# Other places for the residual add, the weighting and the normalization of two batches in the last cross-attention of a decoder kernel

## What was changed

`add(1)` moves from behind `quantize_y` of batch 0 to step 15, and `rstd(5, 1)` on ScalarE into the loop at step 15. `normalize(5, 0)` moves from behind step 15 to step 12, and `weighted(1)` from step 12 to step 13. `normalize(5, 1)` stands ahead of `weighted(2)` now.

```diff
-        WEIGHTED_AT = (None, None, 1, 0)
...
     def scalar_e(act, rstd, d_tail):
...
                 if t == 3 and b:
                     invert_sums(b - 1)
-                if t == 3 and b == 2:
-                    rstd(5, 0)
-            rstd(5, 1)
+                if t == 3 and b >= 2:
+                    rstd(5, b - 2)
             invert_sums(B - 1)
             quantized_out(act, 0)
             silu(act, 0)
...
     def vector_e(dve, link, stats, normalize, add_to_stream, d_tail):
...
                 shift(n)
                 d_tail(n)
-                if t == WEIGHTED_AT[b]:
+                if t == 1 and b >= 2:
                     weighted(b - 2)
-                if t == 3 and b == 2:
-                    add(0)
-            normalize(5, 0)
+                if t == 3 and b >= 2:
+                    add(b - 2)
+                if t == 0 and b == 3:
+                    normalize(5, 0)
             quantize_y(dve, link, 0)
-            add(1)
+            normalize(5, 1)
             weighted(B - 2)
-            normalize(5, 1)
             quantize_y(dve, link, 1)
             weighted(B - 1)
             hidden(dve, link, 0, None)
```

## What the kernel has to compute

```python
# ... layer 0, and the attention of layer 1
x = x + _L1_xattn_ref(_layernorm(x), ctx_1024, mask, Wq, bq, Wkv, bkv, Wout, bout, 16)   # 16 heads of 8
x = x + _L1_ffn_ref(_layernorm(x), w_gate, w_up, w_down)

# in _L1_xattn_ref
scores = einsum('bhid,bhjd->bhij', q, k) * scale
attn = softmax(scores)
out = einsum('bhij,bhjd->bhid', attn, v) @ Wout + bout

# in _L1_ffn_ref: blocks of 16 values quantized to FP4 and back, then matmuls
h = silu(fp4_linear(x, w_gate)) * fp4_linear(x, w_up)
return fp4_linear(h, w_down)
```

## Where the time went without the edit

| what | before |
|---|---|
| median of 3 runs | 1221.26 us (1218.99 to 1228.28) |
| the profiled execution, its own time | 1221.26 us |
| its span | 1219.5 us |
| TensorE busy | 1113.1 us (91%) |
| VectorE busy | 880.7 us (72%) |
| ScalarE busy | 884.6 us (73%) |
| GpSimd busy | 586.6 us (48%) |
| TensorE busy, 1134.0 to 1150.0 us | 10.32 of 16.00 us |
| VectorE busy, 1134.0 to 1150.0 us | 15.28 of 16.00 us |

### Its profile

One profiled execution on the slowest core, in us unless ns is written; L12 is line 12 of the kernel. 1 busy time (PEld: TensorE's weight loads), 2 busy tenths in 40 slices (PEclk: granted clock), 3 DMA queues, 4 the chain that ended last, 5 costly groups with the idle time before them and its releaser, 6 DMA issues.

```text
span 1219.5 us, 17146 instructions
## 1 busy us (share of the span) xinstructions
PE 1113.1 (91%) x6131; PEld 578.4 (47%) x6131; DVE 880.7 (72%) x1728; ACT 884.6 (73%) x1163; POOL 586.6 (48%) x426
## 2 busy tenths in 40 slices
PE   6999999999999999997888888889998799999757
PEld 3444444444444444432333232267776576665446
DVE  5776767766777667766888989635754967676997
ACT  2999999999989998994566767755554666675422
POOL 1877777777767777597345545103331100000123
PEclk9999999999999999996889999899998999999879
DMA  7200000000000000020000000000001000000000
GB/s 171 75 1 1 1 1 1 1 1 1 1 1 1 1 2 1 1 70 1 19 1 1 1 1 1 2 1 1 1 1 65 1 1 1 1 1 1 1 10 26
DMA packets 25695, 14.24 MB, mean 12 GB/s; under 512 B 14622, under 2 KB 24588, under 8 KB 25484
## 3 DMA queue, kind: packets, MB, share of 16 engines
q1 hardware_dynamic: 25612, 13.15, 4.0%
HBM read 12.09 MB, written 1.05 MB: 11 GB/s over the span
## 4 chain that ended last, share of the span: by engine, by line
PE 34%; POOL 31%; issue 18%; DVE 15%; ACT 2%; POOLq 0%; DMA 0%; DVEq 0%; ACTq 0%
DVE ARENA L1177 6%; POOL ARENA L2806 6%; POOL ARENA L2804 6%; POOL ARENA L2800 6%; PE PS L1048 5%; POOL WQ L2817 3%; POOL ARENA L2830 3%; PE PS L918 3%; PE PS L1432 2%; PE PS L1022 2%; PE PS L1456 2%; PE PS L1423 2%; PE PS L850 2%; PE PS L866 2%; POOL WQ L2819 2%
## 5 line engine op out<-in xcount | busy, mean ns | idle before, releaser
L2656 DVE TENSOR_SCALAR ARENA<-PS,ARENA 128x512 f32<-128x512 f32 x256 | 171.6, 743 | 50.2 <-PE PS L2290 49.7
L1177 DVE TENSOR_REDUCE ARENA<-PS 128x1 f32<-128x512 f32 x256 | 161.2, 685 | 29.8 <-PE PS L866 29.3
L1093 ACT ACTIVATE ARENA<-PS 128x1024 f32<-128x1024 f32 x128 | 128.8, 1026 | 55.9 <-PE PS L904 55.8
L2474 ACT ACTIVATE ARENA<-ARENA 128x2048 f32<-128x2048 f32 x64 | 122.0, 1912 | 48.0 <-DVE ARENA L2656 47.4
L2290 PE MATMUL PS<-ARENA 64*128 64x512 f32 x512 | 137.5, 635 | 0.0
L2481 ACT ACTIVATE ARENA<-ARENA,consts_sb 128x2048 f32<-128x2048 f32 x64 | 124.8, 1997 | 0.4
L2300 PE MATMUL PS<-ARENA 128*64 128x512 f32 x512 | 119.7, 610 | 1.8 <-issue 1.8
L2487 ACT ACTIVATE ARENA<-ARENA 128x2048 f32<-128x2048 f32 x64 | 118.5, 1900 | 0.0
L1358 POOL TENSOR_TENSOR ARENA<-ARENA 128x512 f32<-128x512 f32 x32 | 40.7, 1272 | 120.8 <-DVE ARENA L1316 120.3
L2632 DVE TENSOR_SCALAR ARENA<-PS 128x512 f32<-128x512 f32 x32 | 22.1, 692 | 96.3 <-PE PS L2265 96.2
L2813 POOL TENSOR_SCALAR WQ<-ARENA,consts_sb 128x512 bf16<-128x512 f32 x32 | 22.2, 695 | 141.9 <-DVE ARENA L2632 141.9
(11 more groups left out here) (315 smaller groups left out, 2543.3 us busy)
## 6 DMA issues: line engine op xcount, KB each, us to landing
ARENA<-in_window_bias_dram SPq DMA_DIRECT2D x1, 1536.0 KB, 6.9
WKVG<-in_L_attn_W_in_dram SPq DMA_DIRECT2D x3, 384.0 KB, 6.2
X<-in_x_dram SPq DMA_DIRECT2D x4, 256.0 KB, 4.1
W<-in_L_ffn_w_dram SPq DMA_DIRECT2D x1, 1024.0 KB
out_dram<-X SPq DMA_DIRECT2D x4, 256.0 KB, 2.3
BV<-in_L_attn_b_in_dram SPq DMA_DIRECT2D x1, 512.0 KB, 6.7
Wout<-in_L_attn_W_out_dram SPq DMA_DIRECT2D x1, 512.0 KB, 5.0
WQ<-in_L_attn_wq_dram SPq DMA_DIRECT2D x1, 512.0 KB, 3.4
```

What stands on the lines that cost most here:

```text
L1093: act.activation(PT[m % PT_SLOTS], bank(("cP", m)), ACT.Exp, scale=0.5).then_inc(sem("c_exp"), 1)
L1177: dve.tensor_reduce(NMX[:, w % 2, t, h:h + 1], bank(("cS", n, j)), AX.X, ALU.max, negate=True).then_inc(sem("c_max"), 1)
L2474: act.activation(chunk(u, half), chunk(u, half), ACT.Sqrt).then_inc(sem("rooted"), 1)
L2656: dve.tensor_scalar(D[:, u % 2, kt, hd, :], bank(("S", u, c)), K2[:, u % 2, kt, hd:hd + 1], 1e-30, ALU.add, ALU.max).then_inc(sem("guarded ...
```

## Forecast, written ahead of the run

The prediction took VectorE to bound the kernel where the change acts. With 0 for ScalarE's removed wait and 0.9 to 1.0 us of new waiting at batch 1's add, +1.0 us in all, it forecast 1222.2 us, range 1217.5 to 1227.

## On the chip

The kernel now needs 0.51% more time.

With the change the kernel takes 1230.45 us (median of 10 runs, 1224.46 to 1234.99), against 1224.67 us for the kernel before in the same sessions (10 runs, 1218.84 to 1230.21). The ratio is 1.0051, with a 95% interval of 1.0026 to 1.0077: slower by about 6 us. The profiled execution with the change took 1226.11 us, its span is 1224.3 us.

The account below looks back on a forecast made before the run.

Parts of the forecast that it names:

- VectorE bounds the kernel here: Three stretches from 1127.00 to 1149.00 us: VectorE busy 7.05 of 7.50, 6.56 of 6.90, 7.29 of 7.60 us.
- slip by 0.37 us: At step 13's shift: normalization (1.11 us) replaces weighting (0.74 us) ahead of it; batch 1's projection then ends at 1135.33 us.
- the add of batch 1 waits 0.9 to 1.0 us: VectorE, shifts done about 1134.45 us, waits for batch 1's projection, formerly covered by quantization; everything later comes +1.0 us.
- ScalarE's wait of 4.87 us for the statistics: ScalarE's wait for batch 1's statistics goes, but first silu ends 1147.56 us, VectorE reads it at 1148.97 us: priced 0.
- the sum: The forecast's total: 0 for ScalarE's wait, and +1.0 us in all from VectorE's wait at batch 1's add.
- the other side: Early quantized batch and ScalarE's 4.87 us wait gate the gate-and-up matmuls: up to 4 us off, 1218 us; faster by over 1%: 0.03.
- Slower by less than 1%: Whole kernel: +1.0 us, 1222.2 us; chances 0.93 within 1%, 0.04 slower by over 1%.

## Afterwards

### Why the prediction was wrong

The main cause of the slowdown is a bank of PSUM, the memory that takes TensorE's results, that is held longer. The change moves VectorE's weighting of batch 1 from step 12 to step 13 and puts the 1.11 us normalization ahead of it. The transposes of step 11 need the bank that this weighting reads. TensorE stood idle ahead of them for 3.04 us in place of 0.62 us, the granted clock fell to its 1.2 GHz level for some 6.8 us, and VectorE then waited 2.01 us for scores and 3.76 us for the projection of batch 1. With another bank given to those transposes, and nothing else of the change undone, the idle time and the clock's fall were gone, and the stretch from the residual add of batch 0 to the first hidden step went from 30.12 to 25.98 us, against 23.76 us before: 4.14 of 6.36 us are the bank's, in one trace of each kernel. The other 2.22 us are a wait of 0.98 us at the add of batch 1 and one of 1.38 us for the first gate-and-up matmuls, 2.36 us together, so nearly all of it.

Point by point:

- The prediction said that VectorE bounds the kernel here, and that the change adds no instruction. This is true of the kernel before: VectorE was busy 7.05 of 7.50 us there, and its instruction count is 1728 in both traces. But that bound held only as long as TensorE kept ahead, and the change ended that.
- It said that exponentials, transposes and the projection of batch 1 slip by 0.37 us, because a normalization of 1.11 us takes the place of a weighting of 0.74 us. This is the step that failed. It followed the data (the weighting feeds the projection, the shift feeds the exponential) and not the bank that the weighting frees. Measured from the add of batch 0, the transposes of step 11 started at 1129.39 - 1125.21 = 4.18 us before and at 1130.06 - 1123.46 = 6.60 us after, 2.42 us later. The projection started at 8.59 us before and at 1137.30 - 1123.46 = 13.84 us after, 5.25 us later. The 2.83 us between the two are nearly all the slower clock: the five groups of matmuls in between took 0.46, 0.89, 0.25, 0.83 and 0.54 us longer, 2.97 us in all. With the bank free, the projection started at 1132.61 - 1123.65 = 8.96 us, 0.37 us later than before: the predicted slip is real once the bank is out of the way.
- It said that the add of batch 1 waits 0.9 to 1.0 us, because the quantization no longer covers the projection. The mechanism is right, and with the bank free the wait was 0.98 us. In the changed kernel the lost cover met a projection 5 us late instead, and the wait was 3.76 us. With the add put back behind the quantization it was 0. The two parts of the change make each other worse: the weighting alone cost 2.17 us, everything but the weighting 2.85 us, both together 6.36 us, 1.34 us over the sum.
- It said that ScalarE's wait of 4.87 us for the statistics is off the path, and priced it at 0. The wait shrank to 1.90 us, and that brought nothing. But a wait for the first gate-and-up matmuls came up, which the sum had at 0; the other side, that these matmuls come up to 4 us earlier, did not happen either. Counted from the add of batch 0 they started at 18.87 us before, at 20.84 us with the bank free and at 25.72 us with the whole change. They need ScalarE's copy, which stands behind the inverted sums of batch 3, and these may overwrite the sums of batch 2 only when VectorE has used them in the weighting of batch 2. The change puts the normalization of batch 1 (1.11 us) ahead of that use. ScalarE then waited 5.24 us for it, where before it waited 0.16 us, and VectorE waited 0.65 us for the matmuls, and 1.38 us with the bank free. The two kernels without this order have 0 and 0.17 us there, the four with it 0.64 to 1.38 us; no run changed this order alone, so it is read from the traces and not shown by a run. The clock has a part in it too: the first eight of these matmuls took 4.30 us in the changed kernel and 5.03 us with the bank free, and that difference of 0.73 us is the one between the two waits. These rows of ScalarE show the wait before, and in the changed kernel the wait, the inversion, the copy and the silu:

```profile
1142.25 0.60 ACT L1834 ACTIVATE ARENA<-PS 128x512 f32<-128x512 f32 x1 [0.16 <-DVE ARENA L1879]
```

```profile
1147.35 0.60 ACT L1833 ACTIVATE ARENA<-PS 128x512 f32<-128x512 f32 x1 [5.24 <-DVE ARENA L1877]
1147.98 0.63 ACT L1835 ACTIVATE ARENA<-ARENA 128x512 f32<-128x512 f32 x1
1148.51 0.57 ACT L1855 COPY ARENA<-PS 128x512 f32<-128x512 f32 x1
...
1151.40 0.76 ACT L2035 ACTIVATE ARENA<-PS 128x704 f32<-128x704 f32 x1 [1.02 <-PE PS L1983]
```

- The forecast was 1222.2 us, range 1217.5 to 1227. Slower by less than 1% held, but mostly for a cause that the forecast did not have, so that much was luck; the size did not hold. It was +1.0 us for a measured ratio of 1.0051 (1.0026 to 1.0077), about +6 us, and the median of 1230.45 us lies outside the range. The forecast also took the centre of its range from three runs with a median of 1221.26 us, where ten runs of the same kernel had 1224.67 us: 3.41 of the 8.25 us between forecast and median come from that, the rest from the size of the effect.

Two sentences of the Trainium skill bear on this. Its page "Perfetto Trace Analysis", section "Matmuls" under "Optimizing Tensor Performance", wants independent matmul groups to rotate through PSUM banks so that the evacuation of one overlaps the matmuls of the next; the traces agree and show the other side of it, since a rotation works only as long as the bank that comes round has been read (0.15 us from the end of the weighting to the first transpose, before and after). Its page "TensorE: Matmul & The Clock Gate", Part 1, section "What's actually happening", says that the throttled state is the default and that activity releases it; the trace agrees, with the clock at 0.50 up to 1136 us in the changed kernel although TensorE had been busy since 1130.06 us.

### What to carry to other kernels

Before moving an instruction that reads a PSUM bank or any other rotating buffer, look up who writes that buffer next, as well as who needs the result: here the next writer mattered by 4 us and the consumer by 0.4 us. The name that a profile gives for a wait can be that of an instruction that only ended at the same moment; if it is not an input of the waiting one, look for the buffer. An instruction that stands behind a long, independent block has that block as cover for whatever it waits for, and moving it forward gives the cover up without filling anything where the engine has no idle time.

### What the runs showed of the hardware

- A short stop of TensorE cost more than itself. An idle time of 3.04 us was followed by some 6 us at the 1.2 GHz level, in which the matmuls took 2.97 us longer; the stop itself had made them 2.42 us late.
- The clock also fell when the stop ahead of the transposes of step 11 was 2.02 us (score matmuls of 1.92 in place of 1.02 us behind it). It did not with 0.62 us there, nor with 1.01 us ahead of those of step 13 with the bank free. The length of the stop does not decide alone: with the bank free, and with the weighting of batch 1 put back at step 12, TensorE stood idle for 2.83 us after the transposes of steps 14 and 15, the clock stayed at 1.00, and the weighted values behind it took 1.06 us, as at full clock. The row with the bank free:

```profile
1137.47 1.06 PE L1778 MATMUL PS<-ARENA,WQ 128*32 128x512 f32 x8 [2.83 <-ACT ARENA L1829]
```

- The time at which the unchanged part of the kernel reaches stage E differs between traces by more than the whole effect (`add(0)` at 1123.46 to 1134.00 us). In the slowest of these, 700 to 800 us has a granted clock of 0.94, against 0.97 in the kernel before. Distances from a common instruction told the kernels apart here, where the interval of the ratio to before included 1 in two of the four experiments and began at 1.0001 in a third.
